# A graph layer in one kernel: four node blocks' gathers issued ahead of the last edge rows, and the last store cut in two

### What does this kernel compute?

```python
msg   = relu(x[src] + edge_attr) + EPS
m     = segment_max(msg, dst)                 # per target node and channel
e     = exp(msg - m[dst])
alpha = e / segment_sum(e, dst)[dst]
agg   = segment_sum(alpha * msg, dst)         # a softmax-weighted sum; 0 where a node has no edge
out   = agg + x
h     = relu(layer_norm(out @ W1.T + b1, g1, be1))
x     = layer_norm_without_scale(x + (h @ W2.T + b2))
```

### What was edited?

- **Gathers ahead.** After the last edge gather POOL loads a number `rows_needed` from memory into a register: 1 if the first four blocks (`AHEAD`) read no row of the last two edge steps, else 2. It then waits until the new semaphore `rows_ready` has that value. SP raises it once when the rows of all steps but the last two have landed, and a second time when all rows and the merged rows have. POOL waits for the second before block 4 (with `j == AHEAD`).
- **Pair rows earlier.** `count_up_to` moves from the middle of step 47 to the end of step 46, `find_block_starts` (with one instruction more, for `rows_needed`) to its middle, `find_pair_rows` from behind the merge to the end of step 47. The two small PE products move to the start of PE's turn.
- **Buffers.** `agg` gets memory of its own, which the setup shares (`rawf`). The rows of the last two steps in `seg_rows`, and the merged rows, are filled with rows of x early on (two transfers on SP's queue in step 4, 512 KB each), so that nothing a gather may address is unwritten.
- **Merge.** Two DVE instructions less; a matrix `mid_move`, made once, does the product with a flag. ACT issues the store of `mid_rows` instead of SP.
- **Node turn.** DVE scales (`h_n`) ahead of `o_sum`; it waits for `rows_ready` 2 before its first write to the buffer that the last rows are stored from.
- **Last block.** Its load of x and its store go in 96 and 10 partitions instead of 106.

```diff
+        even = tail_nodes // 16 * 16
+        last_parts = [(0, even)] + ([(even, tail_nodes)] if even < tail_nodes else [])
...
@@ SP, edge stage
+                    if s.known and s.j == RE:
+                        for row, rows in ((LATE, 2 * HALF - LATE), (2 * HALF + LATE, 2 * HALF - LATE + 2)):
+                            sp.dma_start(seg_rows[row:row + rows, :], x[0:rows, :]).then_inc(late_filled, 16)
@@ SP, end of the edge stage
+            sp.wait_ge(zero_stored, 16)
+            sp.wait_ge(late_filled, 32)
+            rows_stored_of(sp, NI - 2)
+            sp.sem_inc(rows_ready, 1)
             sp.wait_ge(turned, NI)
...
-            sp.wait_ge(m_dve, MERGED)
-            sp.dma_start(seg_rows[MID_ROW:MID_ROW + 2, :], mid_rows[:, :]).then_inc(mid_stored, 16)
+            rows_stored_of(sp, NI)
+            sp.wait_ge(mid_stored, 16)
+            sp.sem_inc(rows_ready, 1)
@@ SP, last block
-                        sp.dma_start(out[s.j * NODES:N, :].rearrange("(p k) c -> p k c", k=K),
-                                     res[0:tail_nodes, s.slot % 4, :, :]).then_inc(out_stored[s.slot], 16)
+                        for p0, p1 in last_parts:
+                            sp.dma_start(last_rows(out, p0, p1), res[p0:p1, s.slot % 4, :, :]).then_inc(out_stored[s.slot], 16)
@@ POOL
-            all_rows_stored(pool)
-            pool.wait_ge(zero_stored, 16)
-            pool.wait_ge(mid_stored, 16)
             pool.wait_ge(p_dve, PAIRS_FOUND)
+            needed = pool.value_load(rows_needed[0:1, 0:1], min_val=1, max_val=2)
+            pool.wait_ge(rows_ready, needed)
             for j in range(NB):
-                wait(pool, o_summed, j - 3)
+                if j == AHEAD:
+                    pool.wait_ge(rows_ready, 2)
+                wait(pool, o_summed, j - AHEAD + 1)
@@ DVE, find_block_starts
+                v.tensor_scalar(rows_needed[:, :], block_end[:, AHEAD - 1:AHEAD], float((NI - 2) * GROUP), 1.0,
+                                ALU.is_gt, ALU.add).then_inc(p_dve, 1)
@@ ACT, end of the edge stage
+            act.wait_ge(m_dve, MERGED)
+            act.wait_ge(late_filled, 32)
+            act.dma_start(seg_rows[MID_ROW:MID_ROW + 2, :], mid_rows[:, :]).then_inc(mid_stored, 16)
```

More of the change, by code:

```diff
@@ L378, in gnn_resnorm, with rows_stored_of @@
         assert whole == 3
-        def all_rows_stored(engine):
+        def rows_stored_of(engine, steps):
             for i in range(RE):
-                engine.wait_ge(rows_stored[i], 32 * len(range(i, NI, RE)))
+                engine.wait_ge(rows_stored[i], 32 * len(range(i, steps, RE)))
         def early(engine, j):
@@ L659, in _ @@
             then(v.memset(mrg[:, :], 0.0), last=False)
+            then(v.tensor_scalar(mid_move[:, :], ident[:, C:P], mid_cnt[:, 3:4], None, ALU.mult), last=False)
             then(v.tensor_tensor(both_halves[:, :], ident[:, 0:C], ident[:, C:P], ALU.add))
@@ L810, in edges @@
                                          ALU.mult, ALU.add).then_inc(a_made, 1)
+                if s and s.known and s.j == NI - 3:
+                    count_up_to()
                 if s and s.known and s.j == NI - 2:
-                    find_block_starts()
+                    find_pair_rows()
             pipeline(dve, edges, NI, RE, 3, 1, back=1 + RE)
@@ L847, in _ @@
             v.tensor_copy(mid_rows[:, :], mid_ps).then_inc(m_dve, 1)
-            find_pair_rows()
             def nodes(slot):
-                s = slot.step(1)
-                if s:
-                    dve.wait_ge(agg_here[s.slot], 16 * PAIRS * s.turn + 16 * PAIRS)
-                    dve.wait_ge(x_here[s.slot], 16 * s.turn + 16)
-                    wait(dve, o_turned, s.j - 1)
-                    v.tensor_tensor(o_sum[:, s.slot % 2], agg[:, s.slot % 4], x_in[:, s.slot], ALU.add).then_inc(o_summed, 1)
                 s = slot.step(-2)
@@ L867, in nodes @@
                                                ALU.add, ALU.mult).then_inc(h_scaled, 1)
+                s = slot.step(1)
+                if s:
+                    dve.wait_ge(agg_here[s.slot], 16 * PAIRS * s.turn + 16 * PAIRS)
+                    parts = len(last_parts) if s.known and s.j == NB - 1 else 1
+                    dve.wait_ge(x_here[s.slot], 16 * s.turn + 16 * parts)
+                    wait(dve, o_turned, s.j - 1)
+                    v.tensor_tensor(o_sum[:, s.slot % 2], agg[:, s.slot % AHEAD], x_in[:, s.slot], ALU.add).then_inc(o_summed, 1)
                 s = slot.step(-4)
@@ L889, in nodes @@
                     t = Step(s.turn, s.slot - 4, R)
+                    if s.known and s.j == 0:
+                        dve.wait_ge(rows_ready, 2)
                     if not t.known or t.j >= 0:
@@ L922, in edges @@
             def edges(slot):
+                n = slot.step(1)
+                if n and n.known and n.j == NI - 1:
+                    pe.wait_ge(p_dve, SUMS_MADE)
+                    t.matmul(below_ps, before_w[:, :], upto[:, :, PAIRS - 1], start=True, stop=True)
+                    t.matmul(total_ps, ones[:, :], upto[:, :, PAIRS - 1], start=True, stop=True).then_inc(p_pe, 1)
                 q = slot.step(-1)
```

67 lines of the change are left out of this document (35 added, 32 removed).

### What does the profiler show before the change?

The page is one execution under the profiler, slowest core; times in us unless marked ns, Lnnn a source line. Parts: engine busy times, 40 slices in busy tenths (PEclk is TensorE's granted clock), DMA queues, the critical chain, the costliest instruction groups (busy, mean ns, idle before and its releaser), DMA issues.

```text
span 829.5 us, 13715 instructions
## 1 busy us (share of the span) xinstructions
PE 660.4 (80%) x3360; PEld 393.6 (47%) x3360; DVE 715.5 (86%) x1268; ACT 658.6 (79%) x1234; POOL 569.4 (69%) x602
## 2 busy tenths in 40 slices
PE   1377787777787777788887774489999999999993
PEld 1244444544454444444454442155565565565552
DVE  4799999999999998899898987169889889889886
ACT  0587987988887877777787743289999999999994
POOL 7777777777777777777777770777777777777400
PEclk9999999999999999888899986599999999999996
DMA  6334444445444444444444335134454554554311
GB/s 103 55 90 104 108 125 113 102 105 130 111 102 102 103 108 110 104 121 106 102 103 101 89 85 171 47 89 142 141 154 141 140 149 136 135 146 136 103 51 49
DMA packets 143021, 91.46 MB, mean 110 GB/s; under 512 B 69668, under 2 KB 121078, under 8 KB 142986
## 3 DMA queue, kind: packets, MB, share of 16 engines
q1 hardware_dynamic: 117802, 64.53, 27.2%
q0 software_dynamic: 18816, 25.73, 15.3%
q10 hardware_dynamic: 6374, 0.90, 0.8%
HBM read 52.31 MB, written 38.79 MB: 110 GB/s over the span
## 4 chain that ended last, share of the span: by engine, by line
POOL 42%; ACT 25%; issue 21%; DVE 5%; PE 3%; DMA 2%; SPq 1%; ACTq 1%; DVEq 0%; POOLq 0%
POOL rows_in L530 40%; ACT state L1138 6%; ACT state L1171 6%; ACT same_bc L1155 5%; ACT work L1149 3%; ACT state L1143 3%; ACT z_log L1161 2%; POOL quot L546 2%; DMA raw<-in_src_dram 1%; DMA rows_in<-in_x_dram,src_idx 1%; PE psum L974 0%; DVE state L740 0%; PE psum L1020 0%; PE psum L961 0%; PE psum L986 0%
## 5 line engine op out<-in xcount | busy, mean ns | idle before, releaser
L530 POOL DMA_INDIRECT rows_in<-in_x_dram,src_idx x368 | 347.9, 945 | 112.1 <-issue 111.2
L546 POOL DMA_INDIRECT quot<-seg_rows,pair_row x196 | 193.6, 988 | 88.3 <-issue 65.0
L1092 ACT ACTIVATE off_p<-node_ids,minus_p 128x128 bf16<-128x128 bf16 x392 | 119.2, 389 | 26.9 <-issue 26.9
L937 PE MATMUL psum<-state,ident 128*128 128x512 f32 x98 | 65.9, 759 | 59.4 <-DVE state L740 59.4
L1020 PE MATMUL psum<-w_t,same_bc 128*128 128x64 f32 x784 | 99.9, 281 | 0.0
L1020 PEld LDWEIGHTS psum<-w_t,same_bc 128*128 128x128 f32 x784 | 92.9, 194 | 11.3 <-issue 11.3
L1029 PE MATMUL psum<-state,mean_w 128*128 128x512 f32 x196 | 96.7, 615 | 1.5 <-ACT state L1138 1.5
L740 DVE TENSOR_TENSOR_SCAN state<-same_bc,state,psum 128x512 f32<-128x512 f32 x49 | 62.3, 1271 | 22.1 <-PE psum L986 21.9
L1085 ACT ACTIVATE psum<-psum 128x512 f32<-128x512 f32 x49 | 28.5, 582 | 65.5 <-PE psum L941 65.3
L785 DVE TENSOR_SCALAR hot_c<-col_ids,dst_c 128x196 bf16<-128x196 bf16 x392 | 76.6, 287 | 1.6 <-issue 1.4
L986 PE MATMUL psum<-ident,rows_in 128*128 128x128 f32 x392 | 59.3, 285 | 20.8 <-DMA rows_in<-in_x_dram,src_idx 20.7
(11 more groups left out here) (185 smaller groups left out, 1295.4 us busy)
## 6 DMA issues: line engine op xcount, KB each, us to landing
seg_rows<-row_out SPq DMA_DIRECT2D x98, 256.0 KB, 3.0
rows_in<-in_x_dram SPq DMA_DIRECT2D x48, 256.0 KB, 2.8
out_dram<-row_out SPq DMA_DIRECT2D x48, 256.0 KB, 2.1
rows_in<-in_edge_attr_dram SPq DMA_DIRECT2D x91, 128.0 KB, 2.5
rows_in<-in_x_dram,src_idx POOLq DMA_INDIRECT x368, 2.5
quot<-seg_rows,pair_row POOLq DMA_INDIRECT x196, 2.7
rows_in<-in_edge_attr_dram ACTq DMA_DIRECT2D x6, 128.0 KB, 4.0
rows_in<-in_x_dram,src_slot POOLq DMA_INDIRECT x24, 2.5
```

The source lines that it names most:

```text
L530: nc.gpsimd.indirect_dma_start(out=x_src[:, slot, k, half, :], out_offset=None, in_=x, in_offset=bass.IndirectOffsetOnAxis(ap=which, axis= ...
L546: nc.gpsimd.indirect_dma_start(out=agg[:, j % 4, 2 * q:2 * q + 2, :].rearrange("p k c -> p (k c)"), out_offset=None, in_=seg_rows[:, :], i ...
L937: t.matmul(drop_ps[:, s.slot % 2, :], ident[:, :], state[:, 0, late(s.slot)], start=True, stop=False, skip_group_check=True)
L1092: ins = a.activation(off_p[:, 2 * k + half, :], node_ids[:, :], ACT.Abs, bias=minus_p[:, bass.ds(h.j * G + k, 1), half])
```

### How fast was the old version?

| | us |
|---|---|
| time, median of 3 executions (829.64 to 829.99) | 829.9 |
| the profiled execution: its time | 831.25 |
| the profiled execution: its span | 829.5 |
| last edge gather issued | 495.9 |
| first node gather issued | 519.6 |
| last store issued | 822.6 |

### What did the forecast say?

POOL bounds the edge stage, ACT and PE the middle of the node stage, so gains lie between the stages and at the end: 13.3 + 4.4 = 17.7 us off 829.9 gives 812.2 us, range 810.0 to 817.2.

### Did it help?

The kernel now needs 2.2% less time.

| | before | after |
|---|---|---|
| time, median, us | 829.94 (829.64 to 831.63, 4 executions) | 811.83 (810.62 to 812.10, 4) |
| ratio | | 0.9775, 95% interval 0.9758 to 0.9792 |
| profiled execution: time, span | 831.25, 829.5 | 812.1, 810.3 |
| first node gather | 519.57 | 502.31 |
| ACT's square of block 3 | 551.38 | 536.08 |

In the medians the change is worth 18.1 us (17.7 were forecast), and between the two profiled executions 19.15 (831.25 - 812.1). Of these 19.15, the last store is issued 15.0 earlier and its own end is 4.2 shorter. Lines have new numbers: before's L530, L546, L859, L866, L1029, L1138, L1171 are L556, L573, L896, L886, L1061, L1173, L1206 of after.

A forecast was written before the change was run, and what follows sets the result against it.

The forecast's parts named there:

- When gathers can begin: Between the stages: first node gather at 503 (501.5 to 505) instead of 519.57, once `pair_row` and landed rows are there.
- Block 0: Start of the node stage on DVE: the sum for block 0 starts at 515.5, 10.3 us earlier.
- The start-up: First node blocks: block 3's square on ACT 13.3 us earlier (8.4 to 15.0 by PE's clock), first averaging taking 3.62.
- What is late next: After block 0's sum: no gather is last; the chain of PE, ACT and DVE on half the clock is.
- The order of `h_n` and `o_sum`: DVE's node turn: scaling ahead of the sum costs 0 to 0.06 us a block, 0 to 2.7 in all; taken as 0.
- the second rival: Gathers are not ahead: only `h_n` ahead of block 3's sum helps, some 2 us; 823.5 us in all, chance 0.05.
- Gathers beside DVE: Gathers issued ahead beside DVE's scans: nothing lost by the rows; by the skill's rule block 2 and later could come late.
- POOL's lead: Steady node stage: block 4 is there at 529, needed at 532 or later, and POOL gains 0.67 us a block.
- The fill: 1 MB fill in step 4 on SP's queue: up to 1.7 us if gathers there landed late; taken as 0.
- The last store: End of the kernel: the store in 96 and 10 partitions saves 4.4 us (3.5 to 4.8).
- the clock did not stay low: Rival on PE's clock in the start-up: it stays low, gain 8.4 + 4.4 = 12.8, 817.1 us, chance 0.06.
- no turn grew longer: Rival on DVE's new order in the node turn: it lengthens every block, 834.7 us at 0.5 a block, chance 0.03.

The follow-up runs named there:

- after_again: The changed kernel run once more, unchanged, as the measure for two kernels beside it: 812.45 us, ratio 0.9781 to the kernel before.
- pair_rows_late: The changed kernel with `find_pair_rows` behind the merge again: 823.70 us, ratio 0.9920 to the kernel before.
- sum_first: The changed kernel with DVE's sum ahead of its scaling (`h_n`) again: 811.89 us, ratio 0.9772 to the kernel before.
- Two_ahead: The changed kernel with POOL's wait for the second count before block 2 instead of block 4: 816.63 us, ratio 0.9834 to the kernel before.
- fill_more: The changed kernel with the 1 MB fill of step 4 repeated in three more steps: 812.29 us, ratio 0.9782 to the kernel before.
- late_gathers: The changed kernel with POOL waiting for the second count of `rows_ready` before block 0 too: 824.91 us, ratio 0.9922 to the kernel before.
- late_sum_first: The changed kernel with POOL waiting for the second count before block 0 and DVE's sum ahead of its scaling: 825.47 us, ratio 0.9940 to the kernel before.

### Why the prediction came out as it did

Forecast 812.2 us, measured 811.83. By its own steps:

- **When gathers can begin.** Forecast 503 (501.5 to 505), measured 502.31, and 501.92 in after_again. The prediction took 0 for step 48's scan, and it lost nothing. `pair_row` was there at 499.5 (forecast 500.3 to 501.9), and SP raised the first count at 501.5, 0.8 ahead of the gather. The register load, taken as 0.5 without a row, was over by 500.3 and added nothing here; it is pair_rows_late that shows its price, 1.2.
- **Block 0.** Forecast 515.5 for the first sum, measured 514.14. Step 48's scan began 0.8 us earlier than in the profile of before (500.30), and from there to the sum it was 13.8 us where the forecast has 14.4. In after_again the sum starts at 513.07, so the spread between executions is of the same size.
- **The start-up.** This is the term that was mis-sized: 13.3 forecast, 15.3 measured at the square of block 3. 1.4 of the 2.0 is the earlier sum just named. The rest is the step "it takes 3.62": the first averaging took 2.83, since the clock came back within it. The prediction had the two ends of this, 8.4 with a low clock (8.5 by its own terms, 13.3 - 1.7 - 3.1) and 15.0 with a full one, and took a value between; 15.3 lies just over the upper end. The runs say that the averaging differs between executions of the same instructions (1.99 and 3.39 us); in after_again the square of block 3 stands at 534.42, 17.0 earlier than in before.
- **What is late next.** "From here no gather is last" held: DVE waited 3.67 for block 2's rows, but PE's transposes of it ran at 523.85, behind the averaging. In sum_first block 3's rows did come last, by 0.9 us at the first scaling. Two_ahead shows how near the edge is: with block 3's rows 5 us later the chain waits.
- **The second count.** Forecast at 519.5 with block 4's gathers at 523: it came at 517.4, those gathers at 522.78, and POOL did not wait.
- **The order of `h_n` and `o_sum`.** Forecast 0 a block and measured 0 (271.2 and 271.5 us for the same work); DVE's slack moved from `z_var` to `h_n` and was not used up. The "some 2 us" that the second rival gave to this order with late gathers is borne out by the profiles (2.0), while the times leave it open (0.6 by the medians, 1.5 by the ratios); with the gathers ahead it is some 0.4.
- **Gathers beside DVE.** The first ten ran beside DVE's last scans and the merge at 0.94 us each, as the rows of before had it. The eleventh began beside the sums of blocks 0 and 1 and took 1.46, so block 2's rows came 0.5 us later; nothing waited for that.
- **POOL's lead.** "POOL gains 0.67 us a block" failed: from 550 us on a block's four gathers took 5.66 us, for the reason given at the end, and so the gain is about 0. The lead of the first blocks was enough: from block 3 on no sum waited.
- **The fill.** Taken as 0 of 0 to 1.7; 0 by fill_more.
- **The last store.** Forecast 4.4 (3.5 to 4.8), measured 6.9 - 2.7 = 4.2 in the profile, 4.1 between the two kernels that move it alone: oversized by 0.2 to 0.3. The transfer took 1.1 us, where "a tenth of the old one's 5.3" gave 0.5.
- **Sum.** In the profiled executions 19.15 against 17.7: undersized by 2.0 and oversized by 0.2, with 0.3 lost between. That the median came out within 0.4 us is partly luck: the profiled execution of before lay 1.3 us over its median, that of after 0.3 over it, and so 1.0 of the error doesn't show in the medians.

The rivals: the clock did not stay low, the gathers were ahead, and no turn grew longer. The mechanism held; what missed is the size of the start-up, and POOL's lead in the steady part, which nothing hung on. That 812.2 and 811.83 lie 0.4 apart is luck as far as the executions of after alone lie 1.5 apart (810.62 to 812.10).

### What carries over to other kernels?

A hole between two stages closes only as far as every input of the next stage is early: here late rows, or late row numbers alone, gave back all 12 us, and a lead of two blocks instead of four gave back 5. Cost the first turns behind such a hole with TensorE at half its clock and again at full, and give the range both, since here the same instructions met either; and count a starved PE there at more than its wait, for its clock may fall once more, as in three profiles here. Look at the DMA shares behind the last store's issue: one of 106 partitions, cut into 96 and 10, ended 4 us sooner.

### What did the runs show of the hardware that was not expected?

- **A gather that begins while DVE reads two tiles of SBUF takes longer.** From 550 us on, POOL's gathers alternate between 0.94 and about 1.3 us. The two engines over one turn in after, DVE first (L896 and L913 read two tiles of SBUF, L908 one of SBUF and one of PSUM):

```profile
560.14 0.68 DVE L896 TENSOR_TENSOR state<-agg,rows_in 128x512 f32<-128x512 f32 x1
...
561.55 0.68 DVE L908 TENSOR_TENSOR work<-psum,rows_in 128x512 f32<-128x512 f32 x1
...
562.98 0.69 DVE L913 SCALAR_TENSOR_TENSOR work<-z_sum,work 128x512 f32<-128x512 f32 x1
```

```profile
560.38 1.26 POOL L573 DMA_INDIRECT agg<-seg_rows,pair_row  x1 [0.30 <-issue]
561.94 0.94 POOL L573 DMA_INDIRECT agg<-seg_rows,pair_row  x1 [0.30 <-issue]
563.19 1.30 POOL L573 DMA_INDIRECT agg<-seg_rows,pair_row  x1 [0.30 <-issue]
```

  Of the 196 node gathers of after, 85 took over 1.0 us. Each of these began while L896, L913 or (once) L927 was running, which all read two tiles of SBUF, and each ended 0.81 to 0.83 us after the end of that operation; the other 111 took at most 0.95. What counts is which of the two starts first: in before, 45 gathers that had such an operation start only behind them took at most 0.95 too, and the operations, L884 for one, kept their usual 0.69. So the page's mean is 1090 ns; before it was 988, with 30 gathers over 1.0 us. Four gathers at 1.25 would be 5.0 us a block; with two long ones POOL takes 5.66, so it no longer gains on the 5.67 of ACT, and its lead stays. Nothing waits for it: from block 3 on DVE's sum never waits for a gather. The Trainium skill, SBUF — State Buffer, section "SBUF: two separate sides", says that a DVE operation with two SBUF inputs locks out a GpSimd one that reads SBUF if it starts first, and the other way round. The trace agrees for the gathers, which read their row numbers there, with some 0.3 us each, and not for the other way, as the DVE operations lost nothing; none of it lies on the path that sets the end.
- **The clock falls again.** After one return to full speed it was back at 0.50 in two_ahead at 532 us and in late_gathers and late_sum_first at 545, each time behind a stretch in which PE waited for rows. In after, with PE busy from 528 on, it stayed at 1.00 until 798. Before and pair_rows_late had PE wait as well, for 1.1 to 1.3 us at a time, and kept it, so what decides is not shown.
